# Four buffers for gated expert outputs, the high parts of queries and keys sent ahead of the low parts, and another order of steps

### What does this kernel compute?

```python
# x: (32, 256, 128) f32; 16 heads of 8; 8 experts, top 2, F = 256
q, k, v = split(x @ qkv_w.T + qkv_b)              # layer A
q, k = rope(q), rope(k)
a = softmax(q @ k.T * scale) @ v
x = layernorm(x + a @ proj_w.T + proj_b)
h = layernorm(x) * ln1_w                          # layer B, causal
x1 = x + attention(h, c_attn_w, c_proj_w)
h = layernorm(x1) * ln2_w                         # layer M, experts
p, sel = top_k(softmax(h @ router_w), 2); p = p / p.sum()
y = gelu(h @ w1[e]) @ w2[e]                       # all 8 experts
x = layernorm(x + x1 + sum_e p[e] * y[e])
```

### Which lines change?

Three things. `tmp` has four buffers instead of two, and VectorE's wait before it overwrites one is for the sum four tiles back. The additions that make the high parts count up semaphores of their own (`highs`), and the first transfer of a layer-A `pack`, which carries only high parts, waits for those; the second (high part of the queries, low part of the keys) waits for the keys' low part and the third (low of the queries, high of the keys) for the queries'. And ORDER is another permutation of the same steps; its beginning and its end are shown.

```diff
@@ ORDER, the beginning @@
-W split 0 | W busy 0 | A in 0 | W split 1 | W busy 1 | A pack 0 | A qk 0 0 | A qk 0 1 | A in 1 | A qk 1 0
-W split 2 | A in 2 | A in 3 | A qk 1 1 | A split 0 | W bias 0 | A v 0 | A max 0 0 | A v 1 | W vals 0 | A max 0 1
+A split 0 | W busy 0 | W split 0 | A in 0 | W split 1 | W busy 1 | A qk 0 0 | A qk 0 1 | A in 1 | W split 2
+A qk 1 0 | A in 2 | A in 3 | A qk 1 1 | W bias 0 | A max 0 0 | A v 0 | A pack 0 | A max 0 1 | A max 0 2 | W busy 2
@@ ORDER, the end @@
-M up 2 2 | M up 2 3 | M logits 3 | M lean 3 | M down 1 0 | M down 1 1 | M route 2 | M up 3 0 | W load 9 | M route 3
-M up 3 1 | M up 3 2 | M down 2 0 | M up 3 3 | M down 2 1 | M down 3 0 | M out 0 | M out 1 | M down 3 1 | M end 0
-M out 2 | M rest 3 | M end 1 | M sum 3 0 | M end 2 | M sum 3 1 | M close 3 0 | M close 3 1 | W busy 7
+M lean 2 | M up 2 3 | M logits 3 | M down 1 0 | M down 1 1 | M route 2 | M down 2 0 | M up 3 0 | M route 3
+M up 3 1 | M up 3 2 | M up 3 3 | M lean 3 | M down 2 1 | M out 0 | M down 3 0 | M down 3 1 | M out 1 | M end 0
+M out 2 | M end 1 | M rest 3 | M sum 3 0 | M end 2 | M sum 3 1 | W busy 7 | M close 3 0 | M close 3 1
@@ -84,6 +84,7 @@
 A_STEPS = {(s, k) for s in "AB" for k in ("v", "mt", "exp", "pv", "ot")} | {("M", "logits"), ("M", "up")}
 P_STEPS = {("W", "busy")}
 BUSY_PRODUCTS = 6
+GATED = 4
 
 
 def banks_of(step):
@@ -213,12 +214,12 @@
         rstd = each("rstd", [P, 2, TILES])
 
         hid = each("hid", [P, NF, T], n=2)
-        tmp = each("tmp", [P, E, C], n=2)
+        tmp = each("tmp", [P, E, C], n=GATED)
 
         rt_f = sb("rt_f", [P, E])
         early = pt[PT_SLOTS - 1][:, :, :].rearrange("p h n -> p (h n)").rearrange("p (g c) -> p g c", c=C)
         wa_f, wb_f = early[:, 0:5, :], early[:, 5:8, :]
-        w1_f = [x[:, :, :].rearrange("p e c -> p (e c)") for x in tmp]
+        w1_f = [x[:, :, :].rearrange("p e c -> p (e c)") for x in tmp[0:2]]
         lg = each("lg", [P, TILES, E])
         ahead = sb("ahead", [P, TILES * E, E])
         rank = each("rank", [P, TILES, E])
@@ -243,6 +244,7 @@
         high_w = sem("high_w")
         hi_done = {s: sem(f"hi_done_{s}") for s in "ABM"}
         qk_hi = sem("qk_hi")
+        highs = [sem("highs_q"), sem("highs_k")]
         parted = [sem("parted_q"), sem("parted_k")]
         scaled = each_sem("scaled")
         packed = {s: each_sem(f"packed_{s}") for s in "AB"}
@@ -324,12 +326,14 @@
                     if s == "A":
                         sp.wait_ge(scaled[u], 2)
                         for w in range(2):
-                            sp.wait_ge(parted[w], u + 1)
+                            sp.wait_ge(highs[w], u + 1)
                     else:
                         sp.wait_ge(a_free, a_done("A", "exp", u, CHUNKS - 1))
                         sp.wait_ge(d_free, d_done("B", "qk", u))
                     flat = qs[u][:, :, :, :].rearrange("p w a n -> p (w a) n")
-                    for part, halves in enumerate((slice(0, 4, 2), slice(1, 3), slice(0, 4, 3))):
+                    for part, halves in ((0, slice(0, 4, 2)), (2, slice(0, 4, 3)), (1, slice(1, 3))):
+                        if s == "A" and part > 0:
+                            sp.wait_ge(parted[part - 1], u + 1)
                         sp.dma_start(qk[u][part:P:LANES, :, :, :].rearrange("p q w n -> p (q w) n"), flat[:, halves, :]).then_inc(packed[s][u], 16)
                 if step == "load":
                     k, pairs = LATE_LOADS[u]
@@ -392,7 +396,8 @@
                         if (u, w) == (0, 1):
                             continue
                         pool.wait_ge(d_free, d_done("A", "qk", u, w))
-                        link(pool.tensor_tensor(qs[u][:, w, 0, :], rot[:, w, 0, :], rot[:, w, 1, :], ALU.add))
+                        pool.tensor_tensor(qs[u][:, w, 0, :], rot[:, w, 0, :], rot[:, w, 1, :], ALU.add).then_inc(highs[w], 1)
+                        pool.wait_ge(highs[w], u + 1)
                         link(pool.tensor_tensor(rot[:, w, 0, :], rot[:, w, 0, :], rot[:, w, 1, :], ALU.add))
                         pool.tensor_tensor(qs[u][:, w, 1, :], rot[:, w, 0, :], qs[u][:, w, 0, :], ALU.subtract).then_inc(parted[w], 1)
                 if (s, step) == ("A", "xpb"):
@@ -429,7 +434,7 @@
                     i = args[1]
                     n = TILES * u + i
                     pool.wait_ge(d_free, d_done("M", "down", u, i))
-                    t = tmp[n % 2]
+                    t = tmp[n % GATED]
                     for half in (4, 2, 1):
                         link(pool.tensor_tensor(t[:, 0:half, :], t[:, 0:half, :], t[:, half:2 * half, :], ALU.add))
                     pool.tensor_tensor(acc[u][:, i, :], t[:, 0, :], x12[u][:, i, :], ALU.add).then_inc(summed, 1)
@@ -677,7 +682,7 @@
                     last.then_inc(full, 1)
                 if step == "sum":
                     i = args[1]
-                    t = tmp[(TILES * u + i) % 2]
+                    t = tmp[(TILES * u + i) % GATED]
                     pe.wait_ge(x12_done, u + 1)
                     pe.matmul(ps[:, 0:C], idf[:, :], x12[u][:, i, :], start=True, stop=False)
                     pe.wait_ge(d_free, d_done("M", "down", u, i))
@@ -767,7 +772,8 @@
                     if (u, w) == (0, 1):
 
                         dve.wait_ge(d_free, d_done(*at))
-                        link(dve.tensor_tensor(qs[u][:, 1, 0, :], rot[:, 1, 0, :], rot[:, 1, 1, :], ALU.add))
+                        dve.tensor_tensor(qs[u][:, 1, 0, :], rot[:, 1, 0, :], rot[:, 1, 1, :], ALU.add).then_inc(highs[1], 1)
+                        dve.wait_ge(highs[1], 1)
                         link(dve.tensor_tensor(rot[:, 1, 0, :], rot[:, 1, 0, :], rot[:, 1, 1, :], ALU.add))
                         dve.tensor_tensor(qs[u][:, 1, 1, :], rot[:, 1, 0, :], qs[u][:, 1, 0, :], ALU.subtract).then_inc(parted[1], 1)
                 if (s, step) == ("B", "qk"):
@@ -836,14 +842,14 @@
                     i = args[1]
                     k = TILES * u + i
                     dve.wait_ge(gate_done, u + 1)
-                    if k >= 2:
-
-                        dve.wait_ge(summed, k - 1)
+                    if k >= GATED:
+
+                        dve.wait_ge(summed, k - GATED + 1)
                     es = slice(0, E // 2) if at == LAST_TILE else slice(0, E)
-                    gated(tmp[k % 2], ps, i, es, u).then_inc(d_free, 1)
+                    gated(tmp[k % GATED], ps, i, es, u).then_inc(d_free, 1)
                 if step == "rest":
 
-                    gated(tmp[(TILES * u + TILES - 1) % 2], ps, TILES - 1, slice(E // 2, E), u).then_inc(d_free, 1)
+                    gated(tmp[(TILES * u + TILES - 1) % GATED], ps, TILES - 1, slice(E // 2, E), u).then_inc(d_free, 1)
                 if step == "sum":
 
                     i = args[1]
```

More of the change, by code:

```diff
@@ L39 @@
 ORDER = """
-W split 0 | W busy 0 | A in 0 | W split 1 | W busy 1 | A pack 0 | A qk 0 0 | A qk 0 1 | A in 1 | A qk 1 0
-W split 2 | A in 2 | A in 3 | A qk 1 1 | A split 0 | W bias 0 | A v 0 | A max 0 0 | A v 1 | W vals 0 | A max 0 1
-A max 0 2 | W busy 2 | A max 0 3 | A max 0 4 | W busy 3 | W busy 4 | A mt 0 0 | A pack 1 | A max 0 5 | A v 2
-A qk 2 0 | A max 0 6 | W busy 5 | W vals 1 | A exp 0 0 | W vals 2 | A exp 0 1 | A qk 2 1 | A max 0 7 | A exp 0 2
-W busy 6 | A max 1 0 | A split 1 | A mt 0 1 | A exp 0 3 | A pack 2 | A max 1 1 | A pv 0 0 | A max 1 2 | A max 1 3
@@ L45 @@
[L45 to L59, removed]
@@ L60 @@
-B max 2 2 | B exp 1 1 | B ut 0 | B exp 1 2 | B max 2 3 | B exp 1 3 | B ot 0 | B max 2 4 | B exp 1 4 | B max 2 5
-B pack 3 | B proj 0 | B v 3 | B exp 1 5 | B max 2 6 | B pv 1 0 | B mt 2 0 | B max 2 7 | B pv 1 1 | B exp 1 6
-B max 3 0 | B exp 1 7 | B max 3 1 | B z 0 | B exp 2 0 | B pv 1 2 | B mt 2 1 | B exp 2 1 | B max 3 2 | B max 3 3
-M in 0 | B exp 2 2 | B pv 1 3 | B exp 2 3 | B max 3 4 | B exp 2 4 | W load 7 | B pv 2 0 | B mt 3 0 | B exp 2 5
-B max 3 5 | B exp 2 6 | B ut 1 | B pv 2 1 | B exp 2 7 | B max 3 6 | B exp 3 0 | B pv 2 2 | B max 3 7 | M logits 0
@@ L65 @@
[L65 to L69, removed]
@@ new lines @@
+A max 0 3 | A v 1 | W busy 3 | W busy 4 | A max 0 4 | A pack 1 | W vals 0 | A mt 0 0 | A max 0 5 | W vals 1 | A v 2
+A qk 2 0 | A max 0 6 | W busy 5 | A exp 0 0 | A exp 0 1 | A qk 2 1 | A max 0 7 | A split 1 | A exp 0 2 | W busy 6
+A max 1 0 | A mt 0 1 | A exp 0 3 | W vals 2 | A pack 2 | A max 1 1 | A pv 0 0 | A max 1 2 | A max 1 3 | A qk 3 0
+A exp 0 4 | A pv 0 1 | A exp 0 5 | A mt 1 0 | A max 1 4 | A qk 3 1 | A exp 0 6 | A xpb 0 | A split 2 | A max 1 5
+A exp 0 7 | A v 3 | A max 1 6 | A pv 0 2 | A max 1 7 | W vals 3 | A exp 1 0 | A pv 0 3 | A pack 3 | A max 2 0
@@ new lines @@
+A mt 1 1 | A ut 0 | A exp 1 1 | A max 2 1 | A exp 1 2 | A max 2 2 | W load 0 | A ot 0 | A split 3 | W load 1
+A max 2 3 | A exp 1 3 | A xpb 1 | A proj 0 | A exp 1 4 | A pv 1 0 | A mt 2 0 | A exp 1 5 | A max 2 4 | A xpb 2
+A exp 1 6 | A pv 1 1 | A max 2 5 | A exp 1 7 | W load 2 | A max 2 6 | A pv 1 2 | A exp 2 0 | A max 2 7 | A z 0
```

(22 more changed lines are left out.)

### Where does the old version spend its time?

One profiled execution on the slowest core, in us unless ns is written; L12 is line 12 of the kernel. 1 busy time (PEld: TensorE's weight loads), 2 busy tenths in 40 slices (PEclk: granted clock), 3 DMA queues, 4 the chain that ended last, 5 costly groups with the idle time before them and its releaser, 6 DMA issues.

```text
span 187.5 us, 4745 instructions; the slowest of 8 cores (183.0 to 187.5 us)
## 1 busy us (share of the span) xinstructions
PE 171.9 (92%) x1917; PEld 115.4 (62%) x1917; DVE 139.8 (75%) x288; ACT 101.6 (54%) x168; POOL 82.1 (44%) x130
## 2 busy tenths in 40 slices
PE   8649899969989999988999999999999999999993
PEld 5436444334334544445544545568889999999992
DVE  7669999996696788899999997774476315722494
ACT  3213166765786685878848688889770360422000
POOL 2196935442400430416834466467003832816642
PEclk9979999995795899999999999999999999999999
DMA  5711020205200052201301101220000000000012
GB/s 97 206 48 45 0 85 26 73 7 145 57 4 2 1 143 57 87 1 32 112 4 57 34 19 47 52 60 0 5 0 3 0 0 3 0 0 3 0 30 84
DMA packets 12088, 7.66 MB, mean 41 GB/s; under 512 B 1953, under 2 KB 11938, under 8 KB 12066
## 3 DMA queue, kind: packets, MB, share of 16 engines
q1 hardware_dynamic: 11778, 7.02, 13.3%
q10 hardware_dynamic: 288, 0.33, 1.0%
HBM read 3.61 MB, written 0.52 MB: 22 GB/s over the span
## 4 chain that ended last, share of the span: by engine, by line
PE 63%; DVE 27%; DMA 3%; ACT 3%; issue 2%; POOLq 0%; POOL 0%; ACTq 0%; DVEq 0%
PE psum L509 17%; PE psum L676 13%; PE psum L627 11%; DVE mx L782 8%; DVE mx L785 6%; PE psum L611 5%; PE psum L583 5%; PE psum L587 3%; DMA pt<-in_w_a 3%; PE psum L514 3%; PE psum L646 2%; ACT pt L486 2%; DVE z L713 2%; PE psum L636 2%; DVE rot L764 1%
## 5 line engine op out<-in xcount | busy, mean ns | idle before, releaser
L486 ACT ACTIVATE pt<-psum 128x1024 f32<-128x1024 f32 (+1 forms) x64 | 56.8, 915 | 12.1 <-PE psum L611 11.7
L782 DVE TENSOR_REDUCE mx<-psum 128x4 bf16<-128x1024 f32 x32 | 37.8, 1220 | 4.9 <-PE psum L583 4.7
L627 PE MATMUL psum<-pt,v 128*32 128x256 f32 (+1 forms) x512 | 32.5, 375 | 0.1
L785 DVE TENSOR_REDUCE mx<-psum 128x6 bf16<-128x768 f32 x32 | 29.7, 953 | 3.8 <-PE psum L587 3.7
L417 POOL TENSOR_TENSOR rstd<-ve,halfc 128x2 f32<-128x2 f32 (+1 forms) x11 | 9.2, 835 | 49.1 <-DVE ve L805 32.3
L676 PE MATMUL psum<-w2s,hid 128*128 128x128 f32 x256 | 29.3, 275 | 0.0
L407 POOL TENSOR_SCALAR_AFFINE_SELECT pt<-pt 128x512 f32<-128x512 f32 x32 | 21.5, 682 | 17.9 <-ACT pt L486 17.3
L676 PEld LDWEIGHTS psum<-w2s,hid 128*128 128x128 f32 x256 | 28.9, 192 | 0.0
L583 PE MATMUL psum<-qk 31*128 31x256 f16 (+1 forms) x256 | 22.8, 265 | 2.1 <-DVE mx L782 1.0
L502 ACT ACTIVATE hid<-psum 128x1024 f32<-128x1024 f32 x16 | 16.3, 1025 | 14.5 <-PE psum L509 14.5
L611 PE MATMUL psum<-qk 32*128 32x256 f16 (+1 forms) x256 | 21.7, 272 | 1.3 <-DVE mx L782 0.7
(11 more groups left out here) (110 smaller groups left out, 223.1 us busy)
## 6 DMA issues: line engine op xcount, KB each, us to landing
qk<-qs SPq DMA_DIRECT2D x24, 128.0 KB, 2.2
tmp<-in_w SPq DMA_DIRECT2D x8, 128.0 KB, 3.1
w2s<-in_w SPq DMA_DIRECT2D x8, 128.0 KB, 2.6
xin<-in_x SPq DMA_DIRECT2D x4, 128.0 KB, 5.1
out<-z SPq DMA_DIRECT2D x3, 128.0 KB, 1.9
ropes<-in_rope SPq DMA_DIRECT2D x1, 256.0 KB, 4.9
qk<-mt SPq DMA_DIRECT2D x16, 4.0 KB
pt<-in_w_a ACTq DMA_DIRECT2D x1, 192.0 KB, 5.3
```

The source lines that it names most:

```text
L486: act.activation(pt[pt_at[at] % PT_SLOTS][:, :, 0:n], src, ACT.Exp, scale=SCALE).then_inc(a_free, 1)
L627: last = pe.matmul(ps[32 * j:32 * j + 32, start:T], v[u][:, kt, 2 * (J * (q // 2) + j) + q % 2, :], probs, start=kt == 0 and q % 2 == 0, s ...
L782: dve.tensor_reduce(mx[u][:, 1:3, heads], ps[:, :].rearrange("p (h t n) -> p t h n", t=TILES, h=2), AX.X, ALU.max).then_inc(d_free, 1)
L785: dve.tensor_reduce(mx[u][:, :, heads], blocks, AX.X, ALU.max).then_inc(d_free, 1)
```

### How long did it take before?

| | before |
|---|---|
| time, median of 3 runs | 188.13 us |
| the profiled execution | 189.22 us, span of the slowest core 187.5 us |
| spans of the 8 cores | 183.0 to 187.5 us |
| TensorE busy (matmul) | 171.9 us, 92% |
| VectorE busy | 139.8 us, 75% |
| ScalarE busy | 101.6 us, 54% |
| GpSimd busy | 82.1 us, 44% |
| chain that ended last | TensorE 63%, VectorE 27%, DMA 3%, ScalarE 3% |
| clock granted to TensorE by 40ths of the span, in tenths | 9979999995795899999999999999999999999999 |

### Did it help?

New time over old: 0.9888, so faster.

The changed kernel takes 186.01 us (median of 4 runs, 185.32 to 187.5) against 188.24 us of the kernel before in the same comparison (188.1 to 188.75): a ratio of 0.9888, 95% interval 0.984 to 0.9936. The spans of its cores go from 181.6 to 184.9 us, where those of before went from 183.0 to 187.5 us. Some executions of every kernel here are disturbed, with a lower clock on the cores of one die or a time more than 1.5% above the kernel's shortest; the ratios and their intervals leave them out, the medians do not, and the profiled execution of before (189.22 us) is one of them.

The account below looks back on a forecast made before the run. Bounds: unit 0's packing at the head, gapless TensorE from 126 us to 176 us, then VectorE's short operations. Sum: 188.13 - 0.4 (head) - 0.15 (tail) - 0.3 (middle) = 187.3 us, range 184.0 to 189.2 us.

Parts of the forecast that it names:

- What bounds the kernel: Whole kernel: packing of unit 0 at the head, TensorE gapless from 126 us to 176 us, VectorE's short operations behind 176.1 us.
- The head: Start of layer A: first transfer about 1.2 us earlier, value product moved behind the first score product; gain about 0.4 us.
- Earlier transfer: Packing of unit 0: first transfer goes out about 1.2 us earlier, the last some 0.6 us; counted within the head's 0.4 us.
- Four buffers: VectorE's waits for a free buffer: TensorE never stands still there, so no gain by themselves up to 176 us.
- Tail: Behind 176 us: 0.9 us of statistics leave between two weighings, 0.55 us becomes a wait; gain 0 to 0.3 us.
- Middle: Between head and tail: the new order moves many steps by a place or two; 0.3 us put on it.
- The clock: Slowest cores: one low-clock stretch less ends 4.0 us earlier; near 184 us if spared, near 191 us if another is added.

### Why the time lay in the range, and the sum was made up wrongly

The main cause of the measured gain (188.24 to 186.01 us, ratio 0.9888) is TensorE's clock on the slowest cores. In the kernel before, some cores fall to 1.2 GHz from 54 to 62 us, which costs such a core 3.1 us by the end of its span, and the time is that of the slowest of eight. Of 16 runs of the kernel before that the ratios count, 14 had at least one core at 186.4 us or more and took 188.14 to 189.18 us; the two that had none took 185.98 and 186.43 us, as long as the changed kernel. (Of all 32, 30 had one at 186.2 us or more.) The changed kernel had no such core in 32. That the clock does it, and not a shorter chain, is shown by the kernel before with eight products done twice in TensorE's gaps ahead of 54 us: more work, no low clock there, 186.94 us and a ratio of 0.9918 (0.9882 to 0.9953), about three quarters of the changed kernel's gain of 1.1%. That the early steps of the new order do it is shown by the kernel with those alone: 0.9881 (0.9827 to 0.9934).

The Trainium skill's page "TensorE: Matmul & The Clock Gate", section "What's actually happening", says that the gate knows two states, half and full rate; by that a mean granted clock of 0.55 to 0.59 over 4 us is a mix of the two, and the trace agrees, with 0.50 from 55 to 57, 57 to 59 and 59 to 61 us, inside a low stretch. Its section "Terms" puts the penalty at the throttled time times one half, an estimate of 3.4 us for 6.8 us at half clock; two cores of one execution that ran alike up to the stretch ended 3.1 us apart.

Point by point:

- **What bounds the kernel.** The prediction had VectorE at the head, TensorE without a gap from 126 us to 176 us, and VectorE's short operations at the end. That holds in the trace after.
- **The head, 0.4 us.** The size was about right, the mechanism held in part. VectorE's first maximum came 0.5 us sooner between cores without low clock at the head (15.47 to 14.94 us), and 0.2 us between two that were low there (16.33 to 16.13 us). On the first pair, though, the first score product had waited 0.42 us for the transfer, and not for the value product ahead of it, so there it took the transfer and the order together: on cores without low clock at the head the transfer alone left the maximum at 15.45 us, and the order alone at 15.44 to 15.95 us.
- **Earlier transfer.** The prediction counted it at the first packing alone, and missed the later ones. The new order puts the packing of unit 1 ahead of the row of maxima of unit 0 on SyncE, whose transfers go out in the order of the list. With the old wait, the new order by itself left those maxima lying for 1.0 us and took 187.71 us (0.9972, interval to 1.0013); with the old order the earlier transfer gave nothing (1.0034, 0.9982 to 1.0086). Under the new order the earlier transfer is worth 0.6 to 1.0 us, on two pairs of cores with the same low time.
- **Four buffers, nothing.** Right: with two buffers in the changed kernel it took 185.53 us, ratio 0.9821, no slower than with four.
- **Tail, 0 to 0.3 us, 0.15 us in the sum.** It was 0: 18.5 us from the last Gelu to the end in both kernels. The weighing of the first half tile came 1.2 us sooner after that Gelu (10.1 to 8.9 us), behind a wait of 0.56 us for its products, near the 0.55 us of the prediction. What was missed is that the statistics taken from ahead of it now stand ahead of the weighing of the other half, which came at 12.3 us instead of 12.1 us.
- **Middle, 0.3 us.** A guess without a row behind it, and the step that failed. At equal clock it is two large terms of opposite sign: 1.2 us gained up to the end of layer A, of which 0.6 to 1.0 us need the earlier transfer, and 0.9 us lost from there to the first Gelu (58.1 to 59.0 us). With the old order put back behind 54 us the loss went (58.0 us) and the kernel took 185.09 us, ratio 0.9794.
- **The clock.** The sum left it out and named it beside itself: cores with one low stretch less end 4.0 us earlier, time near 184 us if the slowest cores are spared. That was where most of the gain came from. The 4.0 us were too much for one stretch, because the two cores compared differed in two: the slower one was also low for 6.8 us at 42 to 49 us, where the other was low for 3.4 us. Between cores that ran alike up to the late stretch, it costs 3.1 us. And once the stretch is gone, other cores, with low clock at the head or at 40 to 48 us, are the slowest, 183.6 to 185.8 us, so the time stops near 186 us and not at 184 us.

So the forecast of 187.3 us had the right side and a range that held, but of its 0.85 us of sum little was there at equal clock, and most of the 2.2 us measured came from what the sum did not contain. Cores with low clock for the same time in the same places ended 0.2 and 0.4 us sooner, or 0.4 us later where the head was low for 10.2 us. A fit over 64 profiled cores (an estimate: the span as a constant for each kernel, plus 0.25 us for each us of low time at the head, 0.40 at 34 to 50.5 us and 0.42 behind) puts the changed kernel 0.2 us under the one before; the scatter about it is 0.4 us. That the sum pointed the right way was luck: a guess for the middle stood for two terms that nearly cancel.

Open: what decides the fall from core to core. In the kernel before, TensorE was busy for the same 5.07 us from 48 to 54 us on one core whose clock fell behind 54 us and on one whose clock did not, and with 5.44 and 5.45 us it fell on two more; with the new early steps it was busy for 5.08 us on one core and the clock held. The fall came only on cores that had been low for 6.8 us at 40 to 49 us, and filling the gaps behind that stretch prevented it on six cores of six. The long stretch itself is rarer after the change: 4 of 8 profiled cores had it before, 7 of 16 with the new early steps and the old waits, and 0 of 24 with the new early steps and the earlier transfer. By the fit above its second 3.4 us cost 1.4 us, so this can be the rest of the gain and part of the worth of the earlier transfer; no run tried it by itself.

### What carries over to other kernels?

When a kernel on many cores is timed by its slowest, compare the cores of one execution first: cores that run the same program and differ in the granted clock, in one stretch only, show what that stretch costs, and the change that keeps TensorE busy just ahead of such a stretch can be worth more than one that shortens the chain. Compare orders only between cores with low clock at the same places, by landmarks (the start of a named operation) and in stretches, so that a gain in one layer and a loss in another are seen as two terms. When steps are reordered, read the order per queue too: a transfer that waits holds up everything behind it on the same issuing engine.

### What did the runs show of the hardware?

More products made a kernel faster: four score products repeated in each of two gaps of 0.45 and 0.37 us, and no profiled core fell to 1.2 GHz behind 54 us (ratio 0.9918). Time at low clock came in three amounts only, 3.4 us, 6.8 us and 10.2 us, in stretches at the head, at 40 to 50 us and at 54 to 63 us on 64 profiled cores. It costs less at the head, where VectorE sets the pace (about 0.25 us for each us), than behind 34 us (about 0.4 us). With TensorE busy without a gap from 126 to 152 us, the granted clock was 1.00 on each of the eight cores of before. The Trainium skill's page "TensorE: Matmul & The Clock Gate", section "Seeing it yourself", tells of a current limiter that takes a die to 13/16 of the clock (1.95 GHz) once three of its cores run dense matmuls; the trace of this kernel does not agree, and the measurement decides here; in those 26 us about 17 us on core 7 were products of 16-bit data and the others of 32-bit data.
